# A fourth residual buffer, and residual tiles issued three steps on, in an eight-core attention and expert layer on Trainium2

## The chip, the cores and the metric

The kernel runs on the 8 cores of one Trainium2 chip, one batch row of 2048 tokens per core, with no exchange between the cores. The metric is the device time of the slowest core in microseconds. Lower is better.

## What is computed

Per core, with x of 2048 tokens by 4096 features:

```
xn  = (x - mean(x)) / sqrt(var(x) + 1e-5)
q   = xn @ Wq               # 32 heads of 128
k,v = xn @ Wkv              # one head of 128 each, shared by all heads
s   = q k^T * 128**-0.5 + slope[h] * (key position - query position), causal
a   = softmax(s) v  ->  (2048, 4096)
z   = (xn @ A^T) * gate     # 64 experts of rank 8; gate: softmax over the top 16 router scores
out = x + a @ Wo + 2 * (z @ B^T)
```

The x in the last line, added to the projected result, is called the residual here.

## The kernel before, in words

The tokens are done in two chunks of 1024 (8 tiles of 128). One list of events, made by `schedule()`, gives the order of the work, and each engine's program walks it and does its own part. For each chunk: the tokens are normalised and transposed to bf16 (`xnT`), multiplied with blocks of the weights (`fill`), the attention runs over 32 heads, then comes the experts' gate, and last the projection stage, events ("out", o).

A projection stage has 128 steps. Step o of a chunk takes column group f = o // 8 (256 of the 4096 output columns) and token tile t = o % 8. TensorE does 32 matmuls (L590) and 4 more (L593) into one of four PSUM buffers of 256 columns, waiting for the add of step o-4. VectorE adds the residual tile `xr` and writes `ost` (L763). ScalarE's queue then copies `ost` out (L858). There are three `xr` and three `ost` buffers of 128 KB. The add of step o waits for the matmuls, for the residual's transfer, and for the output copy of step o-3. GpSimd loads the weights of a column group (`wo`, two slots, 2304 KB as bf16 in on-chip memory, read as f32) when TensorE has done the last step of the group before the last (L429).

The projection stage of the first chunk has more in it: the second chunk's tokens are normalised in its gaps. Each of its eight tiles comes as 16 pieces of 256 KB (events "h", issued by SyncE at L382), 8 for VectorE's statistics ("sh", L616) and the same 8 again for ScalarE's normalisation ("aph", L794), in five buffers. Piece m belongs to step 7m // 8; it is used three steps on, after that step's add. It is issued when piece m-5 has been used. A tile therefore takes 14 steps. In 7 of its 14 steps ScalarE normalises; four blocks of eight transposes on TensorE ("tb", L453) follow at steps 11, 13, 15 and 17 from the tile's first piece, each needing the normalisation of the step before, and a projection of 32 matmuls ("vr", L467) at step 18, which needs the copies of the last blocks by VectorE (L640) and ScalarE (L802). The last tile's blocks stand at steps 115 to 118.

SyncE walks the list in order. At ("out", o) it waits until the add of step o-3 is done and issues the residual tile of step o (L393); then it comes to the pieces of step o:

```python
if o >= 3:
    E.wait_ge(v_o, o - 2)
E.dma_start(out=xr[o % 3], ...).then_inc(d_xr[o % 3], 16)
```

ScalarE, at ("out", o), waits for the add of step o before it issues the output copy, and only then comes to that step's normalisations.

Of the kernel before, what the change touches and what calls it, by code (L numbers as in the profile page):

```python
# [7 lines left out]
F32 = mybir.dt.float32  # L8
# [8 lines left out]
CH = 1024  # L17
NT = CH // 128
# [11 lines left out]
FW = D // FB  # L30
# [151 lines left out]
def build_program():  # L182
    nc = bass.Bass("TRN2", target_bir_lowering=False)

    dx = nc.dram_tensor("x", [S, D], F32, kind="ExternalInput").ap()
# [36 lines left out]

    wo_slot = [R[:, 4608 * i:4608 * (i + 1)].bitcast(BF16).rearrange("p (k n) -> p k n", n=FW)
               for i in range(2)]
    io = wr[:, 4096:7168].bitcast(F32)
    xr = [io[:, FW * i:FW * (i + 1)] for i in range(3)]
    ost = [io[:, FW * (3 + i):FW * (4 + i)] for i in range(3)]
    wslot = [wr[:, 4096 * i:4096 * (i + 1)].rearrange("p (k n) -> p k n", n=128)
             for i in range(2)]

# [23 lines left out]

    def stats(t):
        return R[:, 9000 + 48 * (t % 2):9048 + 48 * (t % 2)] if t < NT else \
            wr[:, 7168:7264].bitcast(F32)

    qrb = [cols[:, 8 * t:8 * t + 8].bitcast(BF16) for t in range(NT)]
    c_eps = cols[:, 64:65]  # L260
# [33 lines left out]
    d_dif = sem("d_dif")  # L294
    d_sel = sem("d_sel")
    d_wo = [sem("d_wo0"), sem("d_wo1")]
    d_xr = [sem("d_xr0"), sem("d_xr1"), sem("d_xr2")]
    d_out = [sem("d_out0"), sem("d_out1"), sem("d_out2")]
    v_own = sem("v_own")
    a_own = sem("a_own")  # L300
# [61 lines left out]
        return g % NG - 66  # L362


    def sync_program(E):
        for e in order:
            if e[0] == "ld":
                t = e[1]
                if t >= 3:
                    E.wait_ge(a_xn, t - 2)  # L370
                E.dma_start(out=stage(t), in_=dx[t * 128:(t + 1) * 128, :]
                            ).then_inc(d_x[t % 3], 16)
                if t == NT - 1:
                    E.dma_start(out=dif[:, 0:S + 128], in_=ddif).then_inc(d_dif, 16)
            elif e[0] == "h":
                m = e[1]
                t, j = NT + m // 16, m % 16
                if m < 5:
                    E.wait_ge(p_q, NG)
                else:  # L380
                    E.wait_ge(*after_eighth(m - 5))
                E.dma_start(out=xh[m % 5], in_=dx[t * 128:(t + 1) * 128,  # L382
                                                  (j % 8) * 512:(j % 8 + 1) * 512]
                            ).then_inc(d_h[m % 5], 16)
            elif e[0] == "out":
                o = e[1]
                f, t = divmod(o % 128, NT)
                c = o // 128
                if o % 128 == 0:
                    E.wait_ge(p_q, (c + 1) * NG)  # L390
                if o >= 3:
                    E.wait_ge(v_o, o - 2)
                E.dma_start(out=xr[o % 3],  # L393
                            in_=dx[c * CH + t * 128:c * CH + (t + 1) * 128, f * FW:(f + 1) * FW]
                            ).then_inc(d_xr[o % 3], 16)
            elif e[0] == "vr" and e[1] == 15:
                E.wait_ge(p_vr, 16)
                E.dma_start(out=dif[:, 0:S + 128], in_=ddif).then_inc(d_dif, 16)
# [199 lines left out]
    def vector_program(E):  # L598
        own = 0
        E.memset(c_eps, 1.0e-5).then_inc(v_eps, 1)  # L600
        for e in order:
# [64 lines left out]
            elif e[0] == "r2":  # L666
                E.wait_ge(v_own, own)
                for j in range(4):
                    op = E.match_replace(r_s2[:, j, :], r_m8a[:, j, :], r_s[:, j, :], -1.0e30)
                op.then_inc(v_own, 1)  # L670
                own += 1
            elif e[0] == "r3":
                E.wait_ge(v_own, own)
                for j in range(4):
                    op = E.max(r_m8b[:, j, :], r_s2[:, j, :])
                op.then_inc(v_own, 1)
                own += 1
            elif e[0] == "r4":
                r = e[1]
                E.tensor_tensor(r_ex, r_s, r_m8a[:, :, 0:1].to_broadcast((128, 4, NE)),  # L680
                                ALU.subtract).then_inc(v_rd, 1)
                E.wait_ge(v_own, own)
                E.tensor_tensor(r_mask, r_s, r_m8b[:, :, 7:8].to_broadcast((128, 4, NE)),
                                ALU.is_ge).then_inc(v_own, 1)
                own += 1
            elif e[0] == "r5":
                r = e[1]
                E.wait_ge(v_own, own)
                E.wait_ge(a_gexp, r + 1)
                E.tensor_tensor(r_s2, r_ex, r_mask, ALU.mult).then_inc(v_own, 1)  # L690
                own += 1
                E.wait_ge(v_own, own)
                E.tensor_reduce(r_z, r_s2, mybir.AxisListType.X, ALU.add).then_inc(v_own, 1)
                own += 1
                E.wait_ge(v_own, own)
                E.reciprocal(r_rz, r_z).then_inc(v_own, 1)
                own += 1
            elif e[0] == "r6":
                E.wait_ge(v_own, own)
                E.scalar_tensor_tensor(r_s, r_s2, 2.0,  # L700
                                       r_rz.rearrange("p (t o) -> p t o", o=1
                                                      ).to_broadcast((128, 4, NE)),
                                       ALU.mult, ALU.mult).then_inc(v_own, 1)
                own += 1
                E.wait_ge(v_own, own)
                E.tensor_copy(r_g2[:, :, 0, :], r_s).then_inc(v_own, 1)
                own += 1
                E.wait_ge(v_own, own)
                E.tensor_tensor(r_g2[:, :, 1, :], r_s, r_g2[:, :, 0, :], ALU.subtract
                                ).then_inc(v_g2, 1)  # L710
            elif e[0] == "rg":
                _, n, r = e
                E.wait_ge(p_t, n + 1)
                o = (r % 2) * 512
                E.tensor_copy(gT2[:, o:o + 512], psTb[n % 2][:, 0:512]).then_inc(v_t, 1)
            elif e[0] == "qev":
                g = e[1]
                c, k = divmod(g, NG)
                b, half = GROUPS[c][k]
                E.wait_ge(p_q, g + 1)  # L720
                cut = slice(half * 512, half * 512 + 512)
                if b == 0:
                    E.tensor_copy(kT[:, c * CH + half * 512:c * CH + half * 512 + 512],
                                  bank_of(g)[:, :]).then_inc(v_q, 1)
                elif b < 33:
                    E.tensor_scalar_mul(qc3[:, b - 1, cut], bank_of(g)[:, :],  # L726
                                        SCALE).then_inc(v_q, 1)
                else:
                    E.wait_ge(a_g, c * 8 + experts_group(g) + 1)
                    E.wait_ge(p_t, context_batch[H * (c + 1) - 1] + 1)  # L730
                    E.tensor_tensor(zg3[:, b - 33, cut], bank_of(g)[:, :], gsb[half], ALU.mult  # L731
                                    ).then_inc(v_q, 1)
            elif e[0] == "rz":
                q = e[1]
                E.wait_ge(a_e, 4 * q + 4)
                if q >= 2:
                    E.wait_ge(a_c, q - 1)
                E.reciprocal(c_rz4[q % 2], c_z4[q % 2]).then_inc(v_rz, 1)  # L738
            elif e[0] == "S":
                _, n, u, off, w = e  # L740
                c, i = divmod(u, UNITS)
                if i == 0:
                    E.wait_ge(d_dif, 16 * (c + 1))
                E.wait_ge(p_s, n + 1)
                if u >= 2:
                    E.wait_ge(a_e, u - 1)
                qt = c * NT + TILES[i % NT]
                at = S - qt * 128 + off
                o = (n % 2) * 1024
                E.scalar_tensor_tensor(sp[u % 2][:, off:off + w], dif[:, at:at + w],  # L750
                                       SLOPES[i // NT], psS[:, o:o + w], ALU.mult, ALU.add
                                       ).then_inc(v_s, 1)
                if off + w == blocks_of(u) * 128:
                    E.wait_ge(v_s, n + 1)
                    E.tensor_reduce(c_m[u % 4], sp[u % 2][:, 0:off + w], mybir.AxisListType.X,  # L755
                                    ALU.max, negate=True).then_inc(v_m, 1)
            elif e[0] == "out":
                o = e[1]
                E.wait_ge(p_o, o + 1)
                E.wait_ge(d_xr[o % 3], 16 * (o // 3 + 1))  # L760
                if o >= 3:
                    E.wait_ge(d_out[o % 3], 16 * (o // 3))
                E.tensor_tensor(ost[o % 3], psS[:, (o % 4) * 512:(o % 4) * 512 + FW], xr[o % 3],  # L763
                                ALU.add).then_inc(v_o, 1)


# [148 lines left out]
```

## Time and profile before

| | us |
|---|---|
| median of 3 runs | 3179.14 (3178.26 to 3182.71) |
| profiled execution | 3181.88 |
| its span on the slowest core (core 1) | 3180.3 |
| spans of the eight cores | 3149.9 to 3180.3 |
| mean granted TensorE clock, core 1 | 0.980 |
| TensorE busy (matmuls), of the span | 2939.1 (92%) |

The profile shows one execution. Engines are busy only while an instruction of theirs runs; TensorE's matmuls are pipelined, so its busy share isn't a share of its peak. The granted clock is the share of full speed that TensorE was given. A wait is idle time of an engine just before an instruction, put down to what ended it. Events ("out", 0) to ("out", 127) lie between 880.9 and 1522 us, the second chunk's between 2673 and 3178 us.

### The profile page before, as it was taken

What the parts mean: (1) busy time and instruction counts of PE and PEld (TensorE: products, weight loads), DVE (VectorE), ACT (ScalarE), POOL (GpSimd) and SP (SyncE); (2) the same over time, 40 slices, a digit from 0 to 9 for tenths busy, and PEclk for the clock granted to TensorE, in tenths of its full rate; (3) what the DMA queues carried; (4) which work ended last, traced back from release to release, by engine and by line L of the source; (5) the groups of instructions that cost most, each with busy time, mean ns of one, the idle gap of its engine ahead of it and who ended that gap; (6) DMA issues with size and microseconds to landing.
All of it is one profiled execution on the core that took longest, in us unless ns stands there. A gap on an engine that the chain in (4) does not pass through costs nothing.

```text
span 3180.3 us, 69545 instructions; the slowest of 8 cores (3149.9 to 3180.3 us)
## 1 busy us (share of the span) xinstructions
PE 2939.1 (92%) x25536; PEld 2078.2 (65%) x25536; DVE 1656.3 (52%) x2145; ACT 1494.7 (47%) x2525; POOL 59.4 (2%) x116
## 2 busy tenths in 40 slices
PE   4899999999987898889999999999999989999999
PEld 3455555555476787779566666666666656888888
DVE  5366666666211111111499999999999971111111
ACT  4366666666301111111288888888888880000000
POOL 0000000000000000000000000000000000000000
PEclk8999999999998899899999999999999999999999
DMA  9222223223486666676311212112121115656563
GB/s 248 54 48 54 48 47 54 51 44 54 73 179 162 161 168 162 155 176 169 59 31 28 41 28 38 31 28 41 28 37 32 28 30 111 149 135 154 131 153 99
DMA packets 109940, 279.91 MB, mean 88 GB/s; under 512 B 12336, under 2 KB 78128, under 8 KB 94512
## 3 DMA queue, kind: packets, MB, share of 16 engines
q0 software_dynamic: 16016, 155.76, 27.1%
q1 hardware_dynamic: 56736, 86.14, 9.4%
q10 hardware_dynamic: 36864, 33.57, 3.1%
q8 instruction: 219, 3.59, 0.4%
q14 instruction: 105, 0.86, 0.1%
HBM read 397.61 MB, written 33.55 MB: 136 GB/s over the span
## 4 chain that ended last, share of the span: by engine, by line
PE 72%; DMA 9%; ACT 8%; DVE 5%; issue 4%; ACTq 0%; SPq 0%; DVEq 0%; POOLq 0%
PE psQ L508 25%; PE psS L590 23%; DMA wr<-x 7%; PE psV L560 7%; PE psS L525 6%; PE psT L534 5%; ACT R L814 3%; PE psS L593 3%; ACT QC L844 2%; PE psV L508 2%; DVE R L750 1%; DMA QC<-x 1%; DVE att L755 1%; ACT R L838 1%; PE psV L467 1%
## 5 line engine op out<-in xcount | busy, mean ns | idle before, releaser
L508 PE MATMUL psQ<-xnT,wr 128*128 128x512 bf16 x4480 | 1052.6, 379 | 41.7 <-DVE QC L726 18.2
L590 PE MATMUL psS<-R,QC 128*128 128x256 bf16 x8192 | 951.2, 275 | 3.6 <-DVE zgT L731 2.9
L590 PEld LDWEIGHTS psS<-R,QC 128*128 128x128 bf16 x8192 | 807.9, 99 | 104.1 <-issue 4.8
L750 DVE SCALAR_TENSOR_TENSOR R<-difsb,psS 128x1024 f32<-128x1024 f32 (+7 forms) x768 | 673.3, 904 | 255.3 <-PE psS L525 225.4
L508 PEld LDWEIGHTS psQ<-xnT,wr 128*128 128x128 bf16 x4480 | 412.5, 98 | 466.8 <-issue 57.0
L814 ACT COPY R<-psT 128x1024 bf16<-128x1024 bf16 (+7 forms) x768 | 563.8, 771 | 322.5 <-PE psT L534 320.1
L755 DVE TENSOR_REDUCE att<-R 128x1 f32<-128x256 f32 (+15 forms) x512 | 658.6, 1286 | 53.9 <-DVE R L750 1.4
L763 DVE TENSOR_TENSOR wr<-psS,wr 128x256 f32<-128x256 f32 x256 | 108.4, 424 | 959.8 <-PE psS L593 568.6
L826 ACT ACTIVATE R<-R,att 128x256 bf16<-128x256 f32 (+15 forms) x342 | 416.9, 1219 | 101.3 <-DVE att L755 100.9
L560 PEld LDWEIGHTS psV<-vS,R 128*128 128x128 bf16 x4352 | 268.9, 98 | 160.2 <-issue 111.1
L560 PE MATMUL psV<-vS,R 128*128 128x128 bf16 x4352 | 326.5, 219 | 34.1 <-ACT R L814 33.9
L525 PE MATMUL psS<-kT,QC 128*128 128x512 bf16 (+3 forms) x1280 | 319.0, 347 | 1.8 <-DVE R L750 1.8
L534 PE MATMUL psT<-identsb,R 128*128 128x128 bf16 x2909 | 221.8, 219 | 4.7 <-ACT QC L844 4.5
L534 PEld LDWEIGHTS psT<-identsb,R 128*128 128x128 bf16 x2909 | 185.7, 98 | 57.1 <-issue 9.1
L826 ACT ACTIVATE zgT<-R,att 128x128 bf16<-128x128 f32 (+15 forms) x170 | 206.9, 1217 | 3.1 <-DVE att L755 3.1
L838 ACT ACTIVATE R<-psV,att 128x128 bf16<-128x128 f32 x512 | 146.5, 369 | 42.3 <-DVE att L738 20.2
L593 PE MATMUL psS<-R,zgT 128*128 128x256 bf16 x1024 | 153.6, 273 | 0.0
L525 PEld LDWEIGHTS psS<-kT,QC 128*128 128x128 bf16 x1280 | 109.2, 98 | 53.8 <-issue 2.7
L774 ACT ACTIVATE cols<-cols 128x1 f32<-128x1 f32 x16 | 4.7, 294 | 292.2 <-DVE cols L623 292.2
L794 ACT ACTIVATE wr<-xnT,cols 128x512 bf16<-128x512 f32 x51 | 40.8, 811 | 179.6 <-DVE wr L763 163.7
L534 PE MATMUL psT<-identsb,zgT 128*128 128x128 bf16 x1443 | 109.9, 219 | 2.2 <-ACT QC L844 2.2
L534 PEld LDWEIGHTS psT<-identsb,zgT 128*128 128x128 bf16 x1443 | 91.9, 98 | 27.8 <-issue 3.8
(75 smaller groups left out, 1032.5 us busy)
## 6 DMA issues: line engine op xcount, KB each, us to landing
wr<-wblk POOLq DMA_DIRECT2D x74, 1024.0 KB, 9.2
R<-wo POOLq DMA_DIRECT2D x32, 2304.0 KB, 16.4
wr<-x SPq DMA_DIRECT2D x256, 128.0 KB, 4.2
out<-wr ACTq DMA_DIRECT2D x256, 128.0 KB, 3.8
xnT<-x SPq DMA_DIRECT2D x103, 256.0 KB, 4.7
QC<-x SPq DMA_DIRECT2D x8, 2048.0 KB, 19.0
gT<-x SPq DMA_DIRECT2D x25, 256.0 KB, 4.2
difsb<-dif SPq DMA_DIRECT2D x2, 1088.0 KB, 9.7
```

The source lines that it names most:

```text
L508: mm = E.matmul(bank_of(g)[:, :], wslot[b % 2][:, kk, :], xn4[:, half * 4:half * 4 + 4, kk, :], start=(kk == 0), stop=(kk == NK - 1))
L525: mm = E.matmul(psS[:, o:o + ww], qc3[:, h, qt * 128:(qt + 1) * 128], kT[:, off + j:off + j + ww], start=True, stop=True)
L534: mm = E.transpose(psTb[n % 2][:, j * 128:(j + 1) * 128], un[u % 3][:, (b + j) * 128:(b + j + 1) * 128], ident[:, :])
L560: mm = E.matmul(psV[:, (u % 4) * 128:(u % 4 + 1) * 128], ut[u % 2][:, j * 128:(j + 1) * 128], vS[:, j * 128:(j + 1) * 128], start=(j == 0) ...
L590: E.matmul(ps, qc3[:, k, t * 128:(t + 1) * 128], wo_slot[f % 2][:, k, :], start=(k == 0), stop=False)
L593: mm = E.matmul(ps, zg3[:, k, t * 128:(t + 1) * 128], wo_slot[f % 2][:, NK + k, :], start=False, stop=(k == 3))
L750: E.scalar_tensor_tensor(sp[u % 2][:, off:off + w], dif[:, at:at + w], SLOPES[i // NT], psS[:, o:o + w], ALU.mult, ALU.add).then_inc(v_s, 1)
L755: E.tensor_reduce(c_m[u % 4], sp[u % 2][:, 0:off + w], mybir.AxisListType.X, ALU.max, negate=True).then_inc(v_m, 1)
L763: E.tensor_tensor(ost[o % 3], psS[:, (o % 4) * 512:(o % 4) * 512 + FW], xr[o % 3], ALU.add).then_inc(v_o, 1)
L814: E.copy(ut[u % 2][:, b * 128:(b + nb) * 128], psTb[n % 2][:, 0:nb * 128]).then_inc(a_t, 1)
L826: E.activation(un[u % 3][:, 0:w], sp[u % 2][:, 0:w], AF.Exp, bias=c_m[u % 4], accum_out=c_z[u % 8]).then_inc(a_e, 1)
L838: op = E.mul(cs[h % 2][:, o:o + 128], psV[:, j * 128:(j + 1) * 128], c_rz[4 * (q % 2) + j])
```

## The change

`xr` gets a fourth buffer (512 more columns of `wr`, and the buffers behind it move), with a fourth semaphore. SyncE issues the residual tile of step n when the add of step n-4 is done. At event ("out", o) it issues the tile of step o+3, ahead of the pieces of step o; at a chunk's first step it issues those of steps 0 to 3. Sizes and numbers of transfers, the three `ost` buffers and all other programs stay.

```diff
-    io = wr[:, 4096:7168].bitcast(F32)
-    xr = [io[:, FW * i:FW * (i + 1)] for i in range(3)]
-    ost = [io[:, FW * (3 + i):FW * (4 + i)] for i in range(3)]
+    io = wr[:, 4096:7680].bitcast(F32)
+    xr = [io[:, FW * i:FW * (i + 1)] for i in range(4)]
+    ost = [io[:, FW * (4 + i):FW * (5 + i)] for i in range(3)]
...
-            wr[:, 7168:7264].bitcast(F32)
+            wr[:, 7680:7776].bitcast(F32)
...
-    d_xr = [sem("d_xr0"), sem("d_xr1"), sem("d_xr2")]
+    d_xr = [sem("d_xr0"), sem("d_xr1"), sem("d_xr2"), sem("d_xr3")]
...
+    def residual(E, o):
+        c = o // 128
+        f, t = divmod(o % 128, NT)
+        if o >= 4:
+            E.wait_ge(v_o, o - 3)
+        E.dma_start(out=xr[o % 4],
+                    in_=dx[c * CH + t * 128:c * CH + (t + 1) * 128, f * FW:(f + 1) * FW]
+                    ).then_inc(d_xr[o % 4], 16)
+
     def sync_program(E):
...
             elif e[0] == "out":
-                o = e[1]
-                f, t = divmod(o % 128, NT)
-                c = o // 128
-                if o % 128 == 0:
+
+                c, o = divmod(e[1], 128)
+                if o == 0:
                     E.wait_ge(p_q, (c + 1) * NG)
-                if o >= 3:
-                    E.wait_ge(v_o, o - 2)
-                E.dma_start(out=xr[o % 3],
-                            in_=dx[c * CH + t * 128:c * CH + (t + 1) * 128, f * FW:(f + 1) * FW]
-                            ).then_inc(d_xr[o % 3], 16)
+                for n in range(o + 3 if o else 0, min(o + 4, 128)):
+                    residual(E, c * 128 + n)
...
-                E.wait_ge(d_xr[o % 3], 16 * (o // 3 + 1))
+                E.wait_ge(d_xr[o % 4], 16 * (o // 4 + 1))
                 if o >= 3:
                     E.wait_ge(d_out[o % 3], 16 * (o // 3))
-                E.tensor_tensor(ost[o % 3], psS[:, (o % 4) * 512:(o % 4) * 512 + FW], xr[o % 3],
+                E.tensor_tensor(ost[o % 3], psS[:, (o % 4) * 512:(o % 4) * 512 + FW], xr[o % 4],
                                 ALU.add).then_inc(v_o, 1)
```

## Rows read from the trace of the kernel before

**Rows 1.** The page's busy times, us (share of the span) and instructions.
```profile
PE 2939.1 (92%) x25536; PEld 2078.2 (65%) x25536; DVE 1656.3 (52%) x2145; ACT 1494.7 (47%) x2525; POOL 59.4 (2%) x116
```

**Rows 2.** Windows of both projection stages: length, busy us, granted clock, DMA share, GB/s.
```profile
core 1: us, PE busy (x) PEld busy (x) DVE busy (x) ACT busy (x) POOL busy (x), PEclk, DMA share, GB/s
880.90:1522.00 641.10, 557.47 (x5121) 494.75 (x5122) 108.02 (x239) 70.77 (x96) 8.44 (x16) 0.93 0.68 164
2673.00:3177.00 504.00, 502.81 (x4606) 450.71 (x4607) 54.50 (x128) 0.00 (x0) 7.39 (x14) 1.00 0.57 135
```

**Rows 3.** Waits, first projection stage: us in total, times, longest.
```profile
DVE wr L763 <- DMA wr<-x: 252.4, 40, 16.7
...
PE psT L453 <- ACT wr L794: 63.2, 10, 10.8
...
PE psV L467 <- ACT xnT L802: 19.7, 2, 11.5
```

**Rows 4.** Timeline, TensorE in the first stage: start, us, instruction, idle before.
```profile
939.89 1.01 PE L453 MATMUL psT<-identsb,wr 128*128 128x128 bf16 x8 [10.78 <-ACT wr L794]
940.70 5.38 PE L590 MATMUL psS<-R,QC 128*128 128x256 bf16 x32
...
982.90 4.00 PE L467 MATMUL psV<-difsb,xnT 128*128 128x144 bf16 x32 [11.46 <-ACT xnT L802]
...
1088.05 1.01 PE L453 MATMUL psT<-identsb,wr 128*128 128x128 bf16 x8 [5.89 <-ACT wr L794]
...
1276.98 3.28 PE L467 MATMUL psV<-difsb,xnT 128*128 128x144 bf16 x26 [8.19 <-ACT xnT L802]
...
1377.13 0.61 PE L453 MATMUL psT<-identsb,wr 128*128 128x128 bf16 x8 [1.50 <-ACT wr L794]
```

**Rows 5.** Timeline around the load of Wo after step 55.
```profile
1173.25 0.53 POOL L429 DMA_DIRECT2D R<-wo  x1 [36.63 <-PE psS L593]
...
1185.22 3.66 PE L590 MATMUL psS<-R,QC 128*128 128x256 bf16 x32
1188.72 0.60 PE L593 MATMUL psS<-R,zgT 128*128 128x256 bf16 x4
1190.66 0.42 DVE L763 TENSOR_TENSOR wr<-psS,wr 128x256 f32<-128x256 f32 x1 [12.91 <-DMA wr<-x]
...
1192.08 0.42 DVE L763 TENSOR_TENSOR wr<-psS,wr 128x256 f32<-128x256 f32 x1 [0.40 <-DMA wr<-x]
...
1194.25 1.01 PE L453 MATMUL psT<-identsb,wr 128*128 128x128 bf16 x8 [4.94 <-ACT wr L794]
```

**Rows 6.** DMA issues between 1172 and 1176: KB each, us from issue to landing.
```profile
R<-wo POOLq DMA_DIRECT2D x1, 2304.0 KB, 16.3
xnT<-x SPq DMA_DIRECT2D x1, 256.0 KB, 15.0
out<-wr ACTq DMA_DIRECT2D x1, 128.0 KB, 16.3
wr<-x SPq DMA_DIRECT2D x1, 128.0 KB, 15.2
```

**Rows 7.** Second stage: timeline around a load, the residual issued behind it, the stage's waits.
```profile
2737.78 0.53 POOL L429 DMA_DIRECT2D R<-wo  x1 [30.91 <-PE psS L593]
...
2754.38 0.83 DVE L763 TENSOR_TENSOR wr<-psS,wr 128x256 f32<-128x256 f32 x2 [8.61 <-DMA out<-wr]
...
wr<-x SPq DMA_DIRECT2D x1, 128.0 KB, 2.6
...
DVE wr L763 <- DMA out<-wr: 117.1, 15, 9.6
```

**Rows 8.** DMA issues, first stage: all its loads; those at 913.93 and 1216.02; piece of 1220.75.
```profile
R<-wo POOLq DMA_DIRECT2D x14, 2304.0 KB, 17.0
...
R<-wo POOLq DMA_DIRECT2D x1, 2304.0 KB, 20.2
...
R<-wo POOLq DMA_DIRECT2D x1, 2304.0 KB, 15.8
...
xnT<-x SPq DMA_DIRECT2D x1, 256.0 KB, 12.5
```

## The prediction

> **What bounds the kernel now.** I read first the page's shares: TensorE is busy for 92% of the span and sets most of it [rows 1], so only a place where TensorE stands still, or runs at its low clock, can pay. Then I set the two projection stages side by side as windows. They hold the same 128 steps of 36 matmuls. The second takes 504.0 us, 3.94 us a step, with TensorE busy throughout and the granted clock at 1.00; the first takes 641.1 us at a clock of 0.93 [rows 2]. The first stage does more: 32 blocks of eight transposes, about 0.45 us each at full clock (half of the 1.01 us that one takes at the low clock), and 8 projections of 2.0 us (half of 4.00) [rows 4], 30 us together. 641.1 - 504.0 - 30 leaves 107 us that are not work.
>
> The list of waits of the first stage names most of it: TensorE waits 63.2 us in L453 (transposes) for ScalarE's normalisation and 19.7 us in L467 for ScalarE's copy, 82.9 us in 12 stalls, and behind both VectorE's add L763 waits 252.4 us for residual tiles [rows 3]. The other 24 us are clock. After the stall of 10.78 us the transposes take 1.01 us and the 32 matmuls behind them 5.38 us, where a step's 32 take 3.66 us (the full clock; the low level of TensorE is half of it) [rows 4, 5]: 2.1 us lost after a stall. The stall of 1.50 us cost no clock (0.61 us for its block). Eleven longer stalls at 2.1 us are 23 us, which closes the sum.
>
> Why residuals are late shows in the time line around one load of Wo. GpSimd issues it at 1173.25, when TensorE has finished the last step of a group; call that step 8k-1. SyncE's residual tile for step 8k+1, issued at 1175.25, is answered only with the load: the load lands after 16.3 us, the piece issued at 1174.83 after 15.0 us, the residual after 15.2 us, and the output copy issued 0.2 us after the load after 16.3 us [rows 5, 6]. Whatever is issued once a load is under way lands with its end. VectorE thus adds step 8k on time, then stands until 1190.66 for step 8k+1 [rows 5]. TensorE can run four PSUM buffers ahead and loses nothing by that alone. But its transposes after step s need ScalarE's normalisation of step s-1, which stands behind that step's add. So it stalls where such a block falls soon after a load: here it stands ready at 1189.32 and starts at 1194.25 [rows 5].
>
> **The change, part by part.** Before, SyncE reaches the residual of step o only after the pieces of step o-1, whose buffers come free in step o-2 or o-3: a lead of two to three steps. After, it waits for the add of o-4 and issues the residual of step o, ahead of the pieces: a lead of four adds, 15.7 us. Issues in number and size are the same (128 residuals a chunk; SyncE's queue has room). VectorE's add costs the same.
>
> Which residuals get in ahead of a load? That of step 8k+1 is now issued after add 8k-3, that of 8k+2 after add 8k-2, about 4 us before the load: both land. That of 8k+3 goes out with the load; in the second stage just such a residual, issued 0.2 us behind the load, landed in 2.6 us [rows 7]. So residuals no longer hold the add of 8k+1 or 8k+2.
>
> What is late next: the add of step 8k+2 needs output buffer (8k+2) mod 3, whose copy was issued after add 8k-1, right behind the load. The second stage, where no pieces run, shows that state already: the add stands until 16.6 us after the load's issue (2754.38 against 2737.78) for the output copy, 15 times, 117.1 us in all [rows 7]. I take the same for the first stage after the change. The piece of step 8k, needed in step 8k+3, lands with the load too, so it costs nothing beyond that.
>
> Now each stall, with the 14 loads after steps 7, 15, ... 111 and the transpose blocks at steps 11, 13, 15, 17 of each 14-step tile, the projection at step 18:
> - Two stalls are projections at step 8k+2 (18 and 74), 11.46 and 8.19 us [rows 4]. They need the add of 8k+1 alone, which is on time: 19.7 us to 0.
> - Three stalls (5.89, 3.45, 1.50 us, the first and the last in [rows 4]) come in the recovery, seven or five steps after the load, because each residual is issued only two or three steps ahead and behind fresh pieces. With four steps' lead they go: 10.8 us to about 0.
> - Seven stalls, 52.4 us (82.9 - 19.7 - 10.8), belong to loads with a block at step 8k+3 (11, 27, 43, 59, 67, 83, 99). This block needs the add of 8k+2, held by the output copy. From that add to the block's start is 2.2 us (1192.08 to 1194.25) [rows 5]; where the block is a tile's first (11 and 67), one more normalisation, 3.0. TensorE stands ready 16.1 us after the load's issue where two earlier blocks lie between (1188.72 + 0.60 - 1173.25) [rows 5], 15.6 with one, 15.2 with none. The load lands in 17.0 us (median; 20.2 the first) and the output copy 0.2 later [rows 8]. So: step 11: 20.4 + 3.0 - 15.2 = 8.2; step 67: 17.2 + 3.0 - 15.2 = 5.0; steps 27 and 83: 17.2 + 2.2 - 15.6 = 3.8 each; steps 43, 59, 99: 3.3 each. Sum 30.7 us.
>
> Stalls go from 82.9 to 31 us, a gain of 52. The clock: 11 long stalls become 7, 4 x 2.1 = 8 us. I add 0 for the first steps (their adds wait for loads already under way before the stage, and no stall of TensorE's belongs to them) and 0 for the second stage, where TensorE is never short [rows 2]. Together 60 us.
>
> Bounds. For the seven stalls: 0 if the output copies get through, 52.4 if the chain behind the load's end stays as it is. For the clock: 0 to 23 us gained. A piece that is now issued after add o-1: it is free of cost where the residual or output was last anyway; at worst it lands behind the residuals queued before it. A piece issued 4.7 us into a load landed 12.5 us later, 1.4 us after that load's end [rows 8], while the block that needs it stands at step 8k+5, which TensorE reaches 6 us or more after the load's end (15.2 + 2 x 3.94 - 17.2): 0.
>
> One rule speaks to the length of a load. The row has 16.3 us for 2304 KB written, 4.72 MB read as f32, 289 GB/s [rows 6]. The Trainium skill, HBM Reference, section "Specifications (TRN2)", gives a core about 358 GB/s with both cores of a pair streaming, by which a load would take an estimated 13.2 us. By that nearly all seven stalls would vanish and the time would be some 3075 us; the trace does not agree, its loads take 15.8 to 20.2 us [rows 8], and the measurement decides.
>
> **Against its own run.** The profiled execution took 3181.9 us for a span of 3180.3 us; the median of the runs is 3179.1. The profiled one becomes 3122; the median 3179.1 - 60 = 3119 us.
>
> **Rivals.**
> 1. *Output copies don't bind in the first stage* (copies issued with the load slip in, as residuals do). Then the seven stalls and all clock loss go: 83 + 23 = 106 us, 3073 us. For it: the residual of 2.6 us [rows 7]. Against: both stages show the output copy landing with the load, 16.3 us [rows 6], and 15 waits in the second [rows 7]. Chance 0.12.
> 2. *Only the stalls at 8k+2 and in the recovery go*: the load's end, or a piece or residual queued with it, is still later than I take, so the seven stalls keep 40 to 52 us. Gain 30 + 5 x 2.1 = 41 us or, with the recovery stalls kept too, 24 us: 3138 to 3155. For it: loads early in the stage take 20.2 us, not 17.0 [rows 8]. Chance 0.22.
> 3. *The pieces become the bound (slower)*. SyncE now stands on add o-1 with the pieces queued behind it, and after a load they pile up behind up to four residuals. Today the loads cost TensorE 107/14 = 7.6 us each. If pieces came late enough to hold blocks at 8k+5 and beyond by more than that, it turns: they would have to land 6 us and more after the load's end, and hold it for longer than 7.6. At 10 us a load the loss is 140 us, 3212 us; against it stand the 1.4 us above. Chance 0.04.
> 4. *Nothing moves*: the residual is not what TensorE's stalls follow, as in the second stage, where 117.1 us of add waits cost no stall [rows 7]. Against: a stall ends 3.6 us after the late add (1190.66 to 1194.25) [rows 5]. 3179 us. Chance 0.04.
>
> **How the numbers follow.** My own case, 3100 to 3138, has 0.58. The range leaves out rival 1's far end, half of rival 2's, and rivals 3 and 4: 3085 to 3147. A change of under 0.2% (6 us) can't be told from none in this kernel. Faster: 0.58 + 0.12 + 0.22 = 0.92; within 0.2%: 0.04; slower: 0.04.
>
> **What the new profile would show.** First-stage window near 580 us, clock about 0.95 to 0.97. TensorE's waits in L467 gone, those in L453 near 31 us in about 7 stalls of 2.5 to 8 us. VectorE's add waits in that stage turned from residual tiles to output copies, some 9 to 10 us at each of 14 loads. The second stage unchanged at 504 us. I'd be wrong if the residual of step 8k+2 lands with the load after all, if pieces appear as a releaser of L616 or L794 ahead of the output copies, or if loads run longer now that they come more often (every 34 rather than 40 us).

## The result: 1.6% faster, by 52 us

| | before | changed |
|---|---|---|
| median of the runs, us | 3180.2 (5 runs) | 3132.3 (5 runs) |
| ratio of changed to before | | 0.9836 (95%: 0.9816 to 0.9855) |
| profiled execution, us | 3181.9 | 3127.7 |
| its slowest core's span, us | 3180.3 | 3126.0 |
| that core's mean granted clock | 0.980 | 0.987 |

Two of the five runs of the changed kernel (3248 and 3431 us) had the cores of one die at a lower clock and are left out of the ratio; the other three lie at 3126.8, 3127.7 and 3132.3 us. 0.9836 of 3180.2 is 3128, a gain of 52 us, where 60 were forecast.

The windows of the two projection stages, columns as in [rows 2], for the changed kernel:

```profile
core 4: us, PE busy (x) PEld busy (x) DVE busy (x) ACT busy (x) POOL busy (x), PEclk, DMA share, GB/s
879.15:1466.00 586.85, 547.33 (x5119) 487.98 (x5120) 108.35 (x239) 70.26 (x96) 8.46 (x16) 0.97 0.74 180
2618.90:3123.00 504.10, 503.12 (x4608) 450.81 (x4608) 54.22 (x128) 0.00 (x0) 7.41 (x14) 1.00 0.56 135
```

The first stage went from 641.1 to 586.9 us; that is the whole of the span's 54.3 us. The second did not move. The waits of the first stage, against [rows 3]:

```profile
DVE wr L768 <- DMA out<-wr: 127.5, 20, 12.6
...
PE psT L458 <- ACT wr L799: 39.5, 8, 9.4
...
DVE wr L768 <- DMA wr<-x: 18.6, 2, 15.4
```

VectorE's adds waited 252.4 us for residual tiles before; now 18.6, all of it in the first steps (at 893.95 and 897.60, ahead of the first of the 14 loads), and 127.5 for output copies. TensorE's 82.9 us in 12 stalls became 39.5 in 8, and none is left at the projections. All eight are in the time line of the changed kernel (start, length, instruction, idle before):

```profile
935.86 1.01 PE L458 MATMUL psT<-identsb,wr 128*128 128x128 bf16 x8 [9.38 <-ACT wr L799]
1011.63 1.01 PE L458 MATMUL psT<-identsb,wr 128*128 128x128 bf16 x8 [5.92 <-ACT wr L799]
1087.73 1.01 PE L458 MATMUL psT<-identsb,wr 128*128 128x128 bf16 x8 [6.58 <-ACT wr L799]
1133.18 0.61 PE L458 MATMUL psT<-identsb,wr 128*128 128x128 bf16 x8 [1.35 <-ACT wr L799]
1162.59 0.62 PE L458 MATMUL psT<-identsb,wr 128*128 128x128 bf16 x8 [4.32 <-ACT wr L799]
1203.29 1.01 PE L458 MATMUL psT<-identsb,wr 128*128 128x128 bf16 x8 [4.99 <-ACT wr L799]
1277.13 1.01 PE L458 MATMUL psT<-identsb,wr 128*128 128x128 bf16 x8 [4.57 <-ACT wr L799]
1349.40 0.61 PE L458 MATMUL psT<-identsb,wr 128*128 128x128 bf16 x8 [2.39 <-ACT wr L799]
```

They are the blocks at steps 11, 27, 43, 53, 59, 67, 83 and 99: the seven that were forecast to stay, and one of 1.35 us in a recovery. Around the load after step 55, which answers to [rows 5, 6], the time line and then the landings (KB each, us from issue to landing):

```profile
1142.19 0.53 POOL L434 DMA_DIRECT2D R<-wo  x1 [32.87 <-PE psS L598]
...
1146.27 0.43 DVE L768 TENSOR_TENSOR wr<-psS,wr 128x256 f32<-128x256 f32 x1 [3.95 <-PE psS L598]
...
1150.20 0.42 DVE L768 TENSOR_TENSOR wr<-psS,wr 128x256 f32<-128x256 f32 x1 [3.50 <-PE psS L598]
...
1160.50 0.42 DVE L768 TENSOR_TENSOR wr<-psS,wr 128x256 f32<-128x256 f32 x1 [9.28 <-DMA out<-wr]
1161.28 0.42 DVE L768 TENSOR_TENSOR wr<-psS,wr 128x256 f32<-128x256 f32 x1 [0.36 <-DMA out<-wr]
```

```profile
R<-wo POOLq DMA_DIRECT2D x1, 2304.0 KB, 17.2
gT<-x SPq DMA_DIRECT2D x1, 256.0 KB, 17.8
wr<-x SPq DMA_DIRECT2D x1, 128.0 KB, 4.5
out<-wr ACTq DMA_DIRECT2D x1, 128.0 KB, 18.0
```

The adds of steps 56 and 57 are now on time, and that of step 58 waits until 1160.50 for the output copy issued at 1142.40, which took 18.0 us. The piece issued beside it took 17.8 us.

### The profile page after: what moved, and what is told of

The parts are those of the page before. It is cut to its first block, busy times and chain, and to the rows that moved or that the text cites. A ratio compares the mean times of both kernels' runs of the same rounds, so it can differ in the third digit from the quotient of the medians.

```text
span 3126.0 us, 69544 instructions; the slowest of 8 cores (3104.1 to 3126.0 us)
## 1 busy us (share of the span) xinstructions
PE 2930.6 (94%) x25536; PEld 2072.0 (66%) x25536; DVE 1656.2 (53%) x2145; ACT 1494.2 (48%) x2525; POOL 59.6 (2%) x116
## 4 chain that ended last, share of the span: by engine, by line
PE 77%; ACT 8%; DMA 6%; DVE 4%; issue 4%; ACTq 0%; DVEq 0%; SPq 0%; POOLq 0%
PE psS L595 26%; PE psQ L513 25%; PE psV L565 7%; PE psS L530 6%; PE psT L539 5%; DMA out<-wr 4%; ACT R L819 3%; PE psS L598 3%; ACT QC L849 2%; PE psV L513 2%; DVE R L755 1%; DMA QC<-x 1%; DVE att L760 1%; ACT R L843 1%; PE psV L472 1%
## 5 line engine op out<-in xcount | busy, mean ns | idle before, releaser
L513 PE MATMUL psQ<-xnT,wr 128*128 128x512 bf16 x4480 | 1053.8, 379 | 41.5 <-DVE QC L731 17.6
L799 ACT ACTIVATE wr<-xnT,cols 128x512 bf16<-128x512 f32 x51 | 40.8, 811 | 179.1 <-DVE wr L768 172.8
```

Source lines behind the costliest of these rows:

```text
L513: mm = E.matmul(bank_of(g)[:, :], wslot[b % 2][:, kk, :], xn4[:, half * 4:half * 4 + 4, kk, :], start=(kk == 0), stop=(kk == NK - 1))
```

## The experiments

Ratios are against the kernel before on the same chip. Its line numbers differ a little between kernels: the add is L765 to L770, the transposes' stall L455 to L458.

**The order alone.** Three residual buffers as before; the issue moves ahead of the pieces, two steps on.

```diff
-                if o >= 3:
-                    E.wait_ge(v_o, o - 2)
-                E.dma_start(out=xr[o % 3], ...)
+                for n in range(o + 2 if o else 0, min(o + 3, 128)):
+                    residual(E, c * 128 + n)   # waits v_o >= n - 2, fills xr[n % 3]
```

> Three residual buffers as before; SyncE issues the residual tile of step o+2 at step o, ahead of the pieces, when the add of step o-1 is done. My theory: what counts is that the residual of step 8k+1 is in ahead of the load of Wo and no residual stands behind fresh pieces; the add of 8k+2 is held by the output copy anyway. So nearly all of the changed kernel's gain: 3127 to 3137 us, adds waiting for output copies rather than residuals in the first stage. Rival (the fourth buffer is what brings it): 3165 to 3180 us, and residual tiles stay the releaser of VectorE's adds.

Measured: 3130.7 us, ratio 0.9837 (0.9811 to 0.9863). In its first stage:

```profile
DVE wr L767 <- DMA out<-wr: 130.4, 15, 11.9
PEld psT L457 <- issue: 42.0, 8, 9.0
...
PE psT L457 <- ACT wr L798: 40.0, 8, 8.8
```

The theory held. The order brings the whole of the gain: the ratio is that of the full change (0.9836), and TensorE's stalls are 40.0 us against 39.5. The fourth buffer is not seen in the time.

**The fourth buffer alone.** Four buffers, but the tile of step o is still issued at step o, behind the pieces of step o-1.

```diff
-                for n in range(o + 3 if o else 0, min(o + 4, 128)):
-                    residual(E, c * 128 + n)
+                residual(E, c * 128 + o)       # waits v_o >= o - 3, fills xr[o % 4]
```

> Four residual buffers, but SyncE issues the tile of step o at step o, at its old place behind the pieces of step o-1. My theory: the wait for the add of step o-3 was never what held SyncE, the pieces' waits were, so a fourth buffer alone moves nothing: 3180 us within 6, VectorE's add waits for residual tiles in the first stage still about 250 us. Rival (the buffer is what brings it): 3125 to 3140 us.

Measured: 3182.3 us, ratio 1.0003 (0.9982 to 1.0025). The adds' waits for residuals are back:

```profile
DVE wr L767 <- DMA wr<-x: 279.4, 40, 20.9
PE psT L457 <- ACT wr L798: 67.2, 10, 14.9
PE psV L471 <- ACT xnT L806: 19.1, 2, 11.4
```

SyncE's own waits in that stage, for its pieces (L390) and for the add that frees a residual buffer (L369):

```profile
SPq L390 <- DVE wr L620: 241.7, 45, 20.1
SPq L390 <- ACT wr L798: 208.8, 45, 14.8
SPq L369 <- DVE wr L767: 36.9, 8, 14.1
```

So it was mostly the waits of the pieces that held SyncE, 450.5 us of them. The residual's own wait was not absent, as I had put it, but small (53.4 us in the kernel before), and easing it moved nothing.

**A fourth output buffer**, added to the changed kernel; the second chunk's statistics move to a part of kT that is free in this stage.

```diff
-    ost = [io[:, FW * (4 + i):FW * (5 + i)] for i in range(3)]
+    ost = [io[:, FW * (4 + i):FW * (5 + i)] for i in range(4)]
...
-                if o >= 3:
-                    E.wait_ge(d_out[o % 3], 16 * (o // 3))
+                if o >= 4:
+                    E.wait_ge(d_out[o % 4], 16 * (o // 4))
```

> The changed kernel with a fourth output buffer (the statistics move to a free part of kT). My theory: after the change the add of step 8k+2 waits only for the output copy of step 8k-1; with four buffers it is on time and the add of 8k+3 waits instead, which no block of transposes at 8k+3 needs. The eight stalls (39.5 us) and the clock loss (some 14 us) go but for a few us: 3075 to 3085 us. Rival (the piece or the residual of that step lands with the load too): the stalls stay, 3120 to 3130 us.

Measured: 3084.5 us, ratio 0.9693 (0.9668 to 0.9717), at the upper end of what I expected. The first stage takes 542.8 us, its clock is 1.00, and few of the stalls are left (the stage's window, columns as in [rows 2], then the waits):

```profile
881.10:1423.90 542.80, 535.87 (x5121) 482.48 (x5122) 109.28 (x239) 70.61 (x96) 8.47 (x16) 1.00 0.79 194
...
PE psT L458 <- ACT wr L799: 4.1, 2, 2.5
PE psV L472 <- ACT xnT L807: 2.7, 1, 2.7
```

The add of step 8k+3 waits instead, which no block needs in time. Below, the load is issued, the adds of steps 8k+1 and 8k+2 are on time, and that of 8k+3 waits:

```profile
1118.53 0.53 POOL L434 DMA_DIRECT2D R<-wo  x1 [34.04 <-PE psS L598]
...
1126.54 0.43 DVE L768 TENSOR_TENSOR wr<-psS,wr 128x256 f32<-128x256 f32 x1 [3.50 <-PE psS L598]
...
1130.91 0.42 DVE L768 TENSOR_TENSOR wr<-psS,wr 128x256 f32<-128x256 f32 x1 [3.36 <-PE psS L598]
...
1139.27 0.42 DVE L768 TENSOR_TENSOR wr<-psS,wr 128x256 f32<-128x256 f32 x1 [7.93 <-DMA out<-wr]
```

This shows, by taking its cause away, that the changed kernel's stalls came from the output copy issued with the load.

**The same memory, spent on the output.** Three residual buffers in the order of the first experiment, four output buffers.

```diff
-    xr = [io[:, FW * i:FW * (i + 1)] for i in range(4)]
-    ost = [io[:, FW * (4 + i):FW * (5 + i)] for i in range(3)]
+    xr = [io[:, FW * i:FW * (i + 1)] for i in range(3)]
+    ost = [io[:, FW * (3 + i):FW * (4 + i)] for i in range(4)]
```

> Three residual buffers issued at step o for step o+2 ahead of the pieces, and four output buffers: the same memory as the changed kernel, the fourth buffer given to the output. My theory: the output copy is the last thing that binds, and the residual of 8k+2 gets in with the load's issue, so this is near the kernel with four of each (3084 us): 3080 to 3092 us. Rival (with the output freed, the lead of the fourth residual buffer is needed, since the residual of step 8k+2 goes out with the load and now and then lands with it): 3105 to 3130 us, with residual tiles back as releaser of VectorE's adds.

Measured: ratio 0.9811 (0.9785 to 0.9837), which is some 3117 us; the runs behind it spread from 3109.6 to 3124.8 us. My theory missed and the rival held. Whether this kernel is faster than the order alone (0.9837, 0.9811 to 0.9863) stays unclear, as the intervals overlap. In its first stage VectorE's adds wait for residual tiles again, and this is a load with what was issued beside it:

```profile
DVE wr L767 <- DMA wr<-x: 159.4, 32, 15.6
PE psT L457 <- ACT wr L798: 34.6, 8, 7.2
```

```profile
R<-wo POOLq DMA_DIRECT2D x1, 2304.0 KB, 16.3
wr<-x SPq DMA_DIRECT2D x1, 128.0 KB, 16.3
out<-wr ACTq DMA_DIRECT2D x1, 128.0 KB, 16.5
```

The residual issued 0.2 us after the load took as long as the load. In this kernel it landed early (4.5 us) at one load of 14; in the changed kernel, where it is the tile of step 8k+3, at five of 14 (2.6 to 4.5 us), and took 13.2 to 20.4 us at the others. With three residual buffers this tile is that of step 8k+2. So with three residual buffers two things hold the add of 8k+2, the output copy and this tile; taking away the one shows the other. With four output buffers the fourth residual buffer is worth the difference of 0.9811 and 0.9693, some 37 us; with three it is worth nothing.

**Split loads.** The changed kernel, each load of Wo in six parts of 384 KB.

```diff
-                    E.wait_ge(p_o, (n - 1) * NT)
-                E.dma_start(out=wo_slot[f % 2]..., in_=dwo[f]).then_inc(d_wo[f % 2], 16)
+                for part in range(6):
+                    ...
+                    E.wait_ge(p_o, (n - 1) * NT + part)
+                    cut = slice(part * 6 * FW, (part + 1) * 6 * FW)
+                    E.dma_start(out=wo_slot[f % 2]...[:, cut], in_=dwo[f][:, cut]
+                                ).then_inc(d_wo[f % 2], 16)
```

> The changed kernel with each load of Wo cut into six parts of 384 KB, issued one per step as TensorE finishes the steps of a group. Same bytes. My theory: small transfers land with the end of a load because it keeps the DMA engines for 16 us in one piece; six parts of some 3 us each leave gaps, nothing is late by more than a few us, and all stalls go: 3070 to 3085 us. Rival (the bytes as such fill the DMA engines): no gain or a loss, 3125 us and more, waits for output copies spread over more steps.

Measured: 3076.4 us, ratio 0.9668 (0.9628 to 0.9708). The first stage's window, and the medians to landing in it:

```profile
880.00:1413.40 533.40, 533.40 (x5121) 481.24 (x5122) 108.73 (x239) 70.61 (x96) 45.38 (x86) 1.00 0.87 198
```

```profile
R<-wo POOLq DMA_DIRECT2D x84, 384.0 KB, 7.8
xnT<-x SPq DMA_DIRECT2D x103, 256.0 KB, 7.3
out<-wr ACTq DMA_DIRECT2D x127, 128.0 KB, 6.9
wr<-x SPq DMA_DIRECT2D x124, 128.0 KB, 6.6
```

TensorE is busy for all of the 533.4 us, which is the 504 + 30 us of pure work counted ahead of the result. Why it works is not quite what I expected: a part takes 7.8 us, not 3, and there are hardly gaps (DMA share 0.87). The small transfers are slower in the median than before (6.6 to 7.3 us against 4.3 to 5.3 in the changed kernel), but their median is now near the length of a part, where those behind a whole load took up to 21.5 us. The edit does two things, it makes each transfer smaller and spreads the parts over six steps; they were not tried apart.

**Split loads in the old order**: the edit of split loads made to the kernel before, so with three residual buffers and this issue left as it was.

```diff
                 if o >= 3:
                     E.wait_ge(v_o, o - 2)
                 E.dma_start(out=xr[o % 3], ...)
```

> The kernel before (three residual buffers, old order) with each load of Wo cut into six parts, one a step. My theory: the lateness of residuals comes from the loads' 16 us alone; with parts of some 3 us a lead of two to three steps is enough: 3072 to 3085 us, as with the changed order. Rival (the order behind the pieces costs something of its own): 3100 us and more.

Measured: 3086.1 us, ratio 0.9708 (0.9692 to 0.9724). That is 1 us above the range of my theory and far from the rival's 3100. VectorE's adds still wait 191.0 us for residuals in that stage, but TensorE's stalls there come to some 9 us (4.6, 2.7 and 2.1).

**Split loads with a fourth output buffer**: both edits on the changed kernel.

```diff
+    ost = [io[:, FW * (4 + i):FW * (5 + i)] for i in range(4)]
...
+                    E.wait_ge(p_o, (n - 1) * NT + part)
```

> The changed kernel with split loads and the fourth output buffer together. If split loads have taken all of TensorE's stalls, the fourth output buffer adds nothing: within 3 us of split loads alone (3076 us). If it is below 3070 us, output copies still cost something between the parts.

Measured: 3075.8 us, ratio 0.9675 (0.9659 to 0.9692); the first stage takes 533.4 us. The theory held: nothing was left for the buffer to bring. The kernel with split loads, the old order and three buffers of each kind, measured on the same chip, is 10 us longer than this one. So order and buffers still have a small price with split loads, and no run splits it between them; the loads in one piece carried the rest.

## Why the prediction was right, and where its sizes were off

- *Stage and bound.* Right: all of the gain is in the first projection stage, out of TensorE's stalls and clock.
- *The adds of 8k+1 and 8k+2 find their residuals.* Right: waits for residuals fell from 252.4 to 18.6 us, and both stalls at the projections went. One support of it was wrong: I took from [rows 7] that a residual issued with the load gets in ahead of it. In the changed kernel it does so at 5 loads of 14. It cost nothing there, since that tile is of step 8k+3, whose add no block needs right after the load; in the kernel with three residual and four output buffers it cost nearly all that the output buffer could bring.
- *The lead.* I put the gain down to a lead of four adds. The order ahead of the pieces was what counted: the buffer alone gave 1.0003, and the order alone, with a lead of three adds, 0.9837. The fourth buffer, which this step counts on for the fourth add of lead, was not needed.
- *Output copies are late next.* Right, and shown by the fourth output buffer: at 13 of the 14 loads the add of step 8k+2 has the copy as its releaser, and with one more output buffer the stalls shrink from 39.5 to 6.8 us. Rival 1 (3073 us) fell, since a copy issued with the load lands with it, 14 times in 14.
- *The seven stalls.* Forecast 30.7 us, measured 38.2 (9.4, 5.9, 6.6, 4.3, 5.0, 4.6, 2.4). This is the term that was too small. I took 17.0 us for all loads but the first, 20.2. These seven took 21.5, 19.2, 20.3, 17.2, 17.1, 17.9 and 16.1 us, 7.1 us more in sum, nearly all of the 7.5. The chain behind a load's end was sized right.
- *Rival 2, the seven stalls keep 40 to 52 us.* It came close. They kept 38.2 us, nearer to its 40 than to the 30.7 forecast, and its reason, loads of 20 us and not 17 early in the stage, is what was seen. Its 3138 us came from all 52.4 us kept, which was not so.
- *The recovery stalls.* Forecast 0, measured 1.4 us, at step 53: the add at 1132.66 had waited 1.40 us for an output copy.
- *The 30 us of extra work.* Half of 1.01 us is 0.5, not 0.45, so the terms as written give 32. The sum was nearly right all the same: with TensorE busy throughout, the split-loads stage took 533.4 us against 504.1, which is 29.3 of extra work.
- *The clock.* Of 24 us, 8 were to come back. After: 586.9 - 504.1 - 30 - 39.5 = 13.3 us left, so 11 came back. Six stalls cost clock, not seven: the stall of 2.39 us cost no clock (0.61 us for its block and 3.66 us for the next 32 matmuls), while the one of 4.32 did (5.32 us for the next 32).
- *The sum.* 43.4 us of stalls and 11 of clock make 54 us in the profiled execution (forecast 60).
- *Rival 3, late pieces.* It fell: neither L621 nor L799 waits for a piece for as much as 1 us in the changed kernel's first stage.
- *Rival 4, nothing moves.* It fell with the stalls, 82.9 to 39.5 us.
- *The load's length.* The measured loads were longer than before, not shorter, the median 17.6 us against 17.0 [rows 8], with the estimate of 13.2 us still further off.

## What to carry to other kernels

Look up, for each wait for a small transfer, which large transfer was issued just before it: a median to landing of 4 us hid that every output copy issued with a 2304 KB load, and 9 of 14 residual tiles, took 13 to 22 us. Giving the late transfer more lead moves the stall to the next transfer in the same position (here the output copy); cutting the large one, and issuing the parts one by one, took the stalls away and needs no memory. And try the two halves of such a change apart: the order of issue did all of it, and the buffer came to count only once output buffers no longer bound.

## What the runs showed of the hardware

Each output copy of 128 KB issued with a load of 2304 KB took about as long as the load. The trace shows how they share the DMA engines. These are the queues of the changed kernel from 1146 to 1157 us, inside the load issued at 1142.19 (packets, MB, share of the DMA engines):

```profile
q0 software_dynamic: 111, 2.05, 94.4%
q1 hardware_dynamic: 96, 0.19, 6.0%
q10 hardware_dynamic: 111, 0.11, 3.0%
```

The sizes fit q0 as the loads' queue, q10 as that of the output copies and q1 as SyncE's. In these 11 us 111 packets of the load went by, some 18 KB each, and with them 111 packets of output copies, some 1 KB each: one for one, however small. How many packets a transfer has shows in the changed kernel's second stage, with 14 loads and 127 output copies:

```profile
q0 software_dynamic: 2070, 33.73, 33.2%
q1 hardware_dynamic: 18432, 16.79, 12.8%
q10 hardware_dynamic: 18288, 16.65, 9.6%
```

That is 148 packets of some 16 KB for a load of 2304 KB, and 144 packets of under 1 KB for a copy of 128 KB. A copy that passes one packet for each of the load's is done about when the load is: 18.0 us beside a load of 17.2. With split loads the same queue has 12873 packets in the first stage, for 84 parts and a block of other weights: some 150 for a part of 384 KB, as many as a whole load, each a sixth as large. The small transfers then have a median of 6.6 to 7.3 us, where parts take 7.8.

The Trainium skill, DMA: Bandwidth & Descriptors, section "Queues, rings and completion order", says that each DMA engine takes turns between the queues with work at packet granularity. The trace agrees, with 111 packets beside 111. Whether a packet in the profile is what that section calls a packet, no run here shows, and no run changed a transfer's packets alone. It also stays open why a residual tile issued 0.2 us after the load slips in ahead at 5 loads of 14 (2.6 to 4.5 us).

The Trainium skill, DMA: Bandwidth & Descriptors, section "Bandwidth", advises transfers of 1 MiB and more for the sake of their bandwidth. In this kernel, where small transfers share the engines with the loads, the same bytes in parts of 384 KB gave the better time, 1.7% below the changed kernel's.
